# Alignment rows: shifted scores, a plain maximum, one exponential a row, and a row's differences on TensorE

**Profiler page.** The page is one execution under the profiler, slowest core; times in us unless marked ns, Lnnn a source line. Parts: engine busy times, 40 slices in busy tenths (PEclk is TensorE's granted clock), DMA queues, the critical chain, the costliest instruction groups (busy, mean ns, idle before and its releaser), DMA issues.

```text
span 642.8 us, 14076 instructions
## 1 busy us (share of the span) xinstructions
PE 373.1 (58%) x3595; PEld 326.1 (51%) x3595; DVE 448.4 (70%) x1539; ACT 394.3 (61%) x1176; POOL 303.5 (47%) x478
## 2 busy tenths in 40 slices
PE   3300000000004787877797767998888789999990
PEld 2200000000002565665566557887887789988990
DVE  4499999999957679899977745667656234343662
ACT  3266666665724888898888925556544446555650
POOL 1097979797923112132365440343454545444331
PEclk9999999999999988888888879899999989999996
DMA  5279855141664333352010010111222221214544
GB/s 113 48 143 179 150 109 106 21 87 35 150 153 130 101 116 116 113 150 73 18 35 27 30 47 14 34 48 43 52 59 64 72 58 56 59 53 117 150 131 114
DMA packets 113292, 54.26 MB, mean 84 GB/s; under 512 B 57102, under 2 KB 108942, under 8 KB 113061
## 3 DMA queue, kind: packets, MB, share of 16 engines
q1 hardware_dynamic: 103758, 43.49, 29.0%
q0 software_dynamic: 4320, 8.47, 4.0%
q10 hardware_dynamic: 5136, 1.41, 1.0%
HBM read 29.61 MB, written 24.19 MB: 84 GB/s over the span
## 4 chain that ended last, share of the span: by engine, by line
PE 34%; DVE 27%; issue 12%; ACT 10%; POOL 5%; DMA 5%; another core or an unknown queue 2%; SPq 1%; ACTq 1%; DVEq 1%; POOLq 0%
PE ps L859 18%; PE ps L869 7%; DVE D L1392 5%; POOL D L1213 3%; ACT sq L1071 3%; DVE D L1380 3%; DVE D L1402 2%; DVE ps L1371 2%; PE ps L781 2%; DMA D<-in_tok_x 2%; DVE mn L1525 2%; POOL D L1205 1%; PE ps L791 1%; PE ps L787 1%
## 5 line engine op out<-in xcount | busy, mean ns | idle before, releaser
L859 PE MATMUL ps<-xcol,wspace 128*128 128x128 f32 x1136 | 144.1, 281 | 20.5 <-ACT xcol L1103 15.9
L859 PEld LDWEIGHTS ps<-xcol,wspace 128*128 128x128 f32 x1136 | 134.7, 194 | 25.0 <-ACT xcol L1103 19.0
L1732 DVE TENSOR_TENSOR sq<-sq,ps 128x512 f32<-128x512 f32 x71 | 48.8, 687 | 86.9 <-PE ps L859 43.5
L1253 POOL DMA_INDIRECT xd_dram<-pay,slot x64 | 62.5, 977 | 94.2 <-ACT sq L1109 66.6
L1292 POOL DMA_INDIRECT y_dram<-ybuf,dest x71 | 69.9, 984 | 74.3 <-ACT ybuf L1117 49.5
L1213 POOL TENSOR_TENSOR D<-D 128x256 f32<-128x256 f32 x130 | 95.0, 733 | 0.0
L731 PE MATMUL ps<-zdiag,ones_f 32*128 32x32 f32 x2 | 0.6, 405 | 160.9 <-DVE zdiag L1448 160.9
L731 PEld LDWEIGHTS ps<-zdiag,ones_f 32*128 32x128 f32 x2 | 0.5, 304 | 161.2 <-DVE zdiag L1448 161.2
L1071 ACT ACTIVATE sq<-sq,mn 128x128 f32<-128x128 f32 x256 | 78.0, 393 | 0.0
L869 PE MATMUL ps<-wdn,sq 128*128 x568 | 77.0, 280 | 1.7 <-ACT ybuf L1117 1.6
L1109 ACT ACTIVATE sq<-ps 128x512 f32<-128x512 f32 x71 | 42.3, 596 | 52.6 <-PE ps L859 52.5
(11 more groups left out here) (223 smaller groups left out, 816.1 us busy)
## 6 DMA issues: line engine op xcount, KB each, us to landing
stage<-xd_dram SPq DMA_DIRECT2D x71, 65.0 KB
D<-th_dram SPq DMA_DIRECT2D x14, 208.0 KB, 5.0
g_dram<-D SPq DMA_DIRECT2D x14, 208.0 KB, 4.6
x_dram<-D SPq DMA_DIRECT2D x14, 208.0 KB, 4.7
wspace<-in_w_up SPq DMA_DIRECT2D x8, 256.0 KB, 3.9
wspace<-in_v_up SPq DMA_DIRECT2D x8, 256.0 KB, 4.8
wdn<-in_w_down SPq DMA_DIRECT2D x8, 256.0 KB, 5.1
out<-thf SPq DMA_DIRECT2D x8, 256.0 KB
```

The lines of the kernel that those rows point to most:

```text
L859: m = nc.tensor.matmul(ps[:, 3 + half, T * n:T * n + T], w[:, T * n:T * n + T], xcol[c % 2], start=True, stop=True)
L1253: pool.indirect_dma_start(xd_dram, bass.IndirectOffsetOnAxis(slot[:, q, j, k:k + 1], 0), pay[q % 3][:, k, j, :], None).then_inc(s_sc[2 * k ...
L1732: V_.tensor_tensor(hid[c % 2], act_up[c % 2], ps[:, 4, :], ALU.mult).then_inc(s_hid, 1)
```

**Old kernel.**

| what | value |
|---|---|
| time, median of 3 | 621.96 us (618.74 to 622.23) |
| span of the profiled execution | 642.8 us |
| busy over the span: PE, DVE, ACT, POOL | 58%, 70%, 61%, 47% |
| 100 to 120 us: PE, DVE, ACT, POOL busy | 0.00, 19.50, 13.87, 17.66 us |
| POOL L1213 (differences), 130 times | 95.0 us |
| POOL L1205 (gauge), 130 times | 39.9 us |
| DVE L1392 (scan of M), 130 times | 44.2 us |
| DVE L1402 (scan of XP), 130 times | 59.4 us |

**Task.**

```python
theta = jnp.einsum('bid,bjd->bij', zx, zy)
A = merged @ W_gap + b_gap[0]
# V[i,j] = theta[i-1,j-1] + logsumexp(V[i-1,j-1], V[i-1,j]+A, V[i,j-1]+A)
aln = jax.vmap(jax.grad(nw_value, argnums=0))(theta, A)
...
h = _L0_tok_ref(x, itok_BS_0_21, ...)
h = h + _L0_attn_ref(_layernorm(h, axis=-1), ...)
h = h + _L0_ffn_ref(_layernorm(h, axis=-1), ...)
```

**Change tried.** The scores are shifted once by -2A on ScalarE (four rows at a time, at least eight steps ahead), so the maximum from above is a plain `tensor_tensor` and the three exponentials need no bias and are one instruction. The differences are formed in PSUM: the identity times two views of the row before and one of the row itself, minus the identity times the gauge row, in one accumulation, in two banks used in turn. GpSimd keeps `gauge`.

```diff
+            def differences(s):
+
+                at = slot_before(s)
+                before, left, n, to = M[:, at, 0:H], M[:, at + 1, 0:H], N[:, s % RING, :], differences_of(s)
+                pe.wait_ge(s_row, s + 1)
+                need(pe, s_coef, s - 1)
+                nc.tensor.matmul(to[:, 0:2, :], eye_sb[:],
+                                 bass.AP(tensor=before.tensor, offset=before.offset, ap=[before.ap[0], [1, 2], [1, H]]),
+                                 start=True, stop=False)
+                nc.tensor.matmul(to[:, 2, :], eye_sb[:], left, start=False, stop=False)
+                pe.wait_ge(s_gauge, s + 1)
+                nc.tensor.matmul(to, less_eye[:],
+                                 bass.AP(tensor=n.tensor, offset=n.offset, ap=[n.ap[0], [0, 3], [1, H]]),
+                                 start=False, stop=True).then_inc(s_diff, 1)
...
+            for s in range(STEPS):
+                differences(s)
+            pe.wait_ge(s_coef, STEPS)
             pe.wait_ge(s_zd, 1)
-            pe.wait_ge(s_gap, 1)
...
-                nc.scalar.activation(w[:, 0, ::2], C3[:, k, 0, :], ACT.Exp, bias=n2a[:, 0:1]).then_inc(s_coef, 1)
-                nc.scalar.activation(w[:, 1:3, ::2], C3[:, k, 1:3, :], ACT.Exp).then_inc(s_coef, 1)
+                nc.scalar.activation(w[:, :, ::2], differences_of(s), ACT.Exp).then_inc(s_coef, 1)
+
+            def shift_costs(first):
+
+                k = SHIFTS.index(first)
+                if first == 0:
+                    act.wait_ge(s_first, 64)
+                if first == FIRST or first in range(ROWS, STEPS, ROWS):
+                    act.wait_ge(s_th[0 if first == FIRST else first // ROWS], 64)
+                rows = TH[:, first:SHIFTS[k + 1], :]
+                nc.scalar.activation(rows, rows, ACT.Identity, bias=n2a[:, 0:1]).then_inc(s_shift, 1)
...
+                    if e < ROWS and i * ROWS + e + AHEAD in SHIFTS[:-1]:
+                        shift_costs(i * ROWS + e + AHEAD)
...
-                pool.tensor_tensor(C3[:, k, :, :].rearrange("p (r d) c -> p r d c", d=2),
-                                   bass.AP(tensor=m.tensor, offset=m.offset, ap=[m.ap[0], [H + 1, 2], [1, 2], [1, H]]),
-                                   bass.AP(tensor=n.tensor, offset=n.offset, ap=[n.ap[0], [0, 2], [0, 2], [1, H]]),
-                                   ALU.subtract).then_inc(s_diff, 1)
...
-                    nc.vector.scalar_tensor_tensor(above(k), cells(M, at, 0, H), n2a[:, 0:1], row(M, at),
-                                                   ALU.add, ALU.max).then_inc(s_above, 1)
+                    nc.vector.tensor_tensor(above(k), cells(M, at, 0, H), row(M, at), ALU.max).then_inc(s_above, 1)
...
-                    dve.wait_ge(s_coef, 2 * (i * ROWS + k + 1))
+                    dve.wait_ge(s_coef, i * ROWS + k + 1)
...
-                    if s == 0:
-                        dve.wait_ge(s_first, 64)
-                    if s == FIRST or (k == 0 and i > 0):
-                        dve.wait_ge(s_th[i], 64)
+                    if s in SHIFTS:
+                        dve.wait_ge(s_shift, SHIFTS.index(s) + 1)
```

More of the change, by code:

```diff
@@ L25, in tower @@
     RING = 3 * ROWS
+    SPARE = 4 * ROWS
     NEG = -100000000.0
@@ L119, in tower @@
         PAIRS = 2 * (H + 1)
-        D = al("D", [128, 4 * H + 2 * RT * (H + 1) + PITCH * PAIRS + (STEPS + RING + 4 * ROWS) * H])
+        D = al("D", [128, 4 * H + 2 * RT * (H + 1) + PITCH * PAIRS + (STEPS + RING + SPARE) * H])
         at, parts = 0, []
-        for shape in ((2, 2 * H), (RT, H + 1), (RT, H + 1), (PITCH, PAIRS), (STEPS, H), (RING, H), (ROWS, 4, H)):
+        for shape in ((2, 2 * H), (RT, H + 1), (RT, H + 1), (PITCH, PAIRS), (STEPS, H), (RING, H), (SPARE, H)):
             size = 1
@@ L129, in tower @@
                          else part.rearrange("p (a c) -> p a c", c=shape[1]))
-        U, M, X, XP, TH, N, C3 = parts
-        free = D[:, at - (RING + 4 * ROWS) * H:at]
+        U, M, X, XP, TH, N, _ = parts
+        free = D[:, at - (RING + SPARE) * H:at]
         tokx = TH[0:V3, SKEW:SKEW + NB * T // H, :].rearrange("p a c -> p (a c)").bitcast(i32)
@@ L153, in tower @@
         uleft = al("uleft", [NV, 2, 2])
+        less_eye = al("less_eye", [128, 128])
         sums4 = al("sums4", [T, 4, NB])
@@ L258, in tower @@
         s_diff = sem("s_diff")
+        s_shift = sem("s_shift")
         s_coef = sem("s_coef")
@@ L380, in above, with differences_of, slot_before @@
             return ps[:, 7, H * (k % 2):H * (k % 2) + H]
+        def differences_of(s):
+            return ps[:, 6 * (s % 2), 0:3 * H].rearrange("p (a c) -> p a c", c=H)
+        def slot_before(s):
+            return slot_of(s // ROWS, s % ROWS)
         def weights_of(s):
-            bank = 1 + s % 6
+            bank = 1 + s % 5
             return ps[:, bank, 0:6 * H].rearrange("p (a c) -> p a c", c=2 * H)
@@ L504, in tower @@
                                                 for a, b in zip(LAST, LAST[1:]) for h in range(2))]
+        AHEAD = 8
+        bounds = (0, FIRST, *range(ROWS, STEPS + 1, ROWS))
+        SHIFTS = [at for lo, hi in zip(bounds, bounds[1:]) for at in range(lo, hi, 4)] + [STEPS]
         @block.sync
@@ L728, in _ @@
             nc.tensor.matmul(ps[:, 1, 0:E], raw_v[:], raw_m[:], start=True, stop=True).then_inc(s_small, 1)
+            def differences(s):
[11 more added lines that the diff above has]
+                                 start=False, stop=True).then_inc(s_diff, 1)
+            pe.wait_ge(s_gap, 1)
+            pe.wait_ge(s_thf, NQ)
+            pe.wait_ge(s_thr, NQ)
+            pe.wait_ge(s_wraw, 1)
+            for s in range(STEPS):
+                differences(s)
+            pe.wait_ge(s_coef, STEPS)
             pe.wait_ge(s_zd, 1)
-            pe.wait_ge(s_gap, 1)
             nc.tensor.matmul(ps[:, 0, 0:NB], ones_f[64:96, :], zdiag[64:96, :], start=True, stop=True).then_inc(s_zp, 1)
@@ L889, in _ @@
             pe.wait_ge(s_consts, 6)
-            pe.wait_ge(s_wraw, 1)
+            pe.wait_ge(s_wraw, 2)
             for n in STEPS_OF_ATTENTION:
@@ L946, in _ @@
             act.wait_ge(s_const, 16 * 10)
+            nc.scalar.activation(less_eye[:], eye_sb[:], ACT.Copy, scale=-1.0).then_inc(s_wraw, 1)
             nc.scalar.activation(below_sb[:], raw_below[:], ACT.Copy)
@@ L951, in _ @@
             act.wait_ge(s_init, 3)
-            ones, of_ones = ones_f[:, 0:H], ps[:, 1:7, 4 * H + 1]
+            ones, of_ones = ones_f[:, 0:H], ps[:, 1:6, 4 * H + 1]
             nc.scalar.activation(bass.AP(tensor=of_ones.tensor, offset=of_ones.offset,
                                          ap=[of_ones.ap[0], of_ones.ap[1], [2, H]]),
-                                 bass.AP(tensor=ones.tensor, offset=ones.offset, ap=[ones.ap[0], [0, 6], [1, H]]),
+                                 bass.AP(tensor=ones.tensor, offset=ones.offset, ap=[ones.ap[0], [0, 5], [1, H]]),
                                  ACT.Copy)
@@ L963, in coefficients @@
                 act.wait_ge(s_diff, s + 1)
-                nc.scalar.activation(w[:, 0, ::2], C3[:, k, 0, :], ACT.Exp, bias=n2a[:, 0:1]).then_inc(s_coef, 1)
-                nc.scalar.activation(w[:, 1:3, ::2], C3[:, k, 1:3, :], ACT.Exp).then_inc(s_coef, 1)
+                nc.scalar.activation(w[:, :, ::2], differences_of(s), ACT.Exp).then_inc(s_coef, 1)
[7 more added lines that the diff above has]
+                nc.scalar.activation(rows, rows, ACT.Identity, bias=n2a[:, 0:1]).then_inc(s_shift, 1)
+            for first in SHIFTS[:-1]:
+                if first < AHEAD:
+                    shift_costs(first)
             def copy_rows(i, end):
@@ L1206, in gauge @@
                                    ALU.add).then_inc(s_gauge, 1)
[L1208 to L1212, removed]
-                pool.tensor_tensor(C3[:, k, :, :].rearrange("p (r d) c -> p r d c", d=2),
-                                   bass.AP(tensor=m.tensor, offset=m.offset, ap=[m.ap[0], [H + 1, 2], [1, 2], [1, H]]),
-                                   bass.AP(tensor=n.tensor, offset=n.offset, ap=[n.ap[0], [0, 2], [0, 2], [1, H]]),
-                                   ALU.subtract).then_inc(s_diff, 1)
[L1218 to L1223, removed]
+            for s in range(STEPS):
+                gauge(s)
             for c in range(BLKS):
@@ L1444, in _ @@
             link(V_.tensor_scalar(tz[ends, :], yz[ends, :], -float(X0_BITS), LN2 / ONE, ALU.add, ALU.mult))
-            link(V_.scalar_tensor_tensor(mz[ends, :], tz[ends, :], n2a[ends, 0:1], M[ends, z, H:H + 1], ALU.add, ALU.add))
+            link(V_.tensor_tensor(mz[ends, :], tz[ends, :], M[ends, z, H:H + 1], ALU.add))
             dve.wait_ge(s_zl, 1)
```

**Effect.** The edit cost 0.86% of the run time.

The kernel with the change took 626.57 us (median of 7, 623.42 to 628.02) against 620.78 us before (median of 7 on the same chips): a ratio of 1.0086, 95% interval 1.0064 to 1.0108. It is slower by 0.9%, some 5.3 us by this ratio and 5.8 us by the two medians.

A forecast was written before the change was run, and what follows sets the result against it. The prediction took VectorE to set the pace of each alignment row: 622 us, minus 8 us for the cheaper maximum, plus 2 us for TensorE's slow stretches, gave 616 us, range 604 to 646 us.

The forecast's parts named there:

- VectorE bounds the row, and a plain maximum saves 0.06 us: Alignment row: VectorE's four gapless instructions set 1.01 us; maximum from 0.26 to about 0.20 us, row to about 0.95 us.
- 130 rows give 8 us: Alignment stage, 130 rows in five blocks: 0.06 us saved in each row, 8 us in all.
- Taking the differences from GpSimd gives little: Alignment row: GpSimd loses its 0.73 us differences but works about a row ahead of VectorE, so little gain alone.
- ScalarE's shifts are no load on the path: Alignment row, ScalarE: two exponentials become one plus a quarter of a shift, adding nothing to the path.
- the stage at 44 to 185 us: Where the change acts: the alignment stage, placed from about 44 to 185 us of the profile.
- 2 us for TensorE at its slow level: First rows and after idle turns between blocks: 5 rows in each of five blocks, about 0.1 us lost each, 2 us.
- The estimates of 0.80 and 1.43 us a row for TensorE: TensorE's three added f32 products per alignment row: about 0.80 us fast, fitting beside a 0.95 us row; 1.43 us slow, not.
- The strongest way to the other side: TensorE slow for 65 alignment rows, 1.43 instead of 0.95 us: 31 us lost, about 645 us; slower by over 1%: 0.36.

**Why the prediction was wrong.**

The prediction was that the change would take the time down by 6 us, to 616 us: 8 us saved on VectorE and 2 us lost to TensorE. The time went up, from 620.78 to 626.57 us. The loss has two causes. ScalarE, which now shifts the scores, waits for a transfer early and holds up exponentials that were ready; with those requests moved later, the time fell by 1.0% (6 us). And TensorE's new work runs at its slow level behind every idle turn between blocks; with TensorE kept occupied there, the time fell by 0.8% (5 us). In the stage the two cost 12.7 us, more than the 7.9 us saved.

**VectorE bounds the row, and a plain maximum saves 0.06 us: right.** The maximum went from 0.265 to 0.210 us (medians) and the steady row from 1.01 to 0.96 us.

**130 rows give 8 us: close, but in part by luck.** Only some twenty steps of a block are steady, and they gave 1.0 us a block (block 3, 20.2 to 19.2 us, with both costs taken away), 5 us in five blocks. Another 4 us came from the first five steps of each block, which the prediction had not counted apart (block 3: the first three fell from 2.41 to 1.96 us, the next two from 2.11 to 1.69 us).

**Taking the differences from GpSimd gives little: right, for the steady row.** With GpSimd forming the differences and the rest of the change kept, the row was 0.96 us as well. In the whole kernel it was less than nothing as the clock stood: with row 11's scores asked for late in both, the time was 620.98 us with TensorE forming the differences and 618.00 us with GpSimd.

**ScalarE's shifts are no load on the path: this step failed.** The prediction weighed the shift by its duration, a quarter of one a row (0.51 us for four rows), and left out its wait. VectorE had waited for a transfer at the row that used it; now ScalarE waits, eight rows sooner, and the exponentials of rows 1 and 2 stand behind it. The scores of row 11 were ready at 40.5 us; before, VectorE used them at 41.2 us and did not wait. Now VectorE stood 6.3 us. The prediction also put the stage at 44 to 185 us, while it runs from 30.7 to 176.5 us: the rows in which the stall falls were outside what it looked at. With that request moved from eight rows ahead to two, and row 15's to five, the step between rows 4 and 5 went from 7.35 to 1.56 us and the ratio from 1.0086 to 1.0022; with the requests for rows 26 and 30 moved as well it was 0.9985. Nothing of TensorE's work was changed in that pair. Part of what came back was TensorE's clock all the same: it stood 4.8 us in the stall, and the four steps behind it were 1.37 to 1.50 us, and 0.96 us without the stall.

**2 us for TensorE at its slow level: this term was mis-sized.** In blocks 2 to 5 it cost 6.1 us: 98.0 us for their rows in the changed kernel, 92.0 us once 12 unused products kept TensorE occupied between the blocks (ratio 1.0004 instead of 1.0086). The prediction had 5 rows a block at 0.1 us, trusting the slack ahead of the weights; it was two or three rows a block that cost 0.4 to 0.6 us each. The estimates of 0.80 and 1.43 us a row for TensorE were close (it ran at 0.77 and 1.49 us); once the slack was used, the rows went at TensorE's own pace. The granted clock was 0.51 from 70 to 75 us, the 1.2 GHz level, after 3.4 us without work, and 1.00 from 75 us. The Trainium skill, TensorE: Matmul & The Clock Gate, Part 1, says that an idle array falls back to half rate and returns to full rate after sustained work; the trace agrees with that. The strongest way to the other side, half of the rows at the slow level and about 645 us, had a right mechanism and the wrong extent: there were 14 slow steps of 125.

The sum as measured, in the stage: blocks 2 to 5 were 2.0 us shorter than before (98.0 against 100.0), block 1 was 7.0 us longer and the turns between blocks 0.2 us shorter in all; that is 4.8 us more, plus a start 0.5 us later. With both costs taken away the stage was 7.9 us shorter than before and the time 0.78% below it (interval 0.48% to 1.08%). So a gain near the predicted one was there to be had, but not in this kernel. The two costs nearly add: against the changed kernel's stage, moving the requests for both transfers took off 7.4 us, the unused products between the blocks 6.7 us, and both 12.7 us; what is missing is about the new wait of 1.5 us for row 11's scores. In the whole times the two together brought 1.6%, where the products alone brought 0.8% and the requests 1.0%.

Left open: why the two repairs together bring 4.8 us of time for 7.9 us of stage, of which about 2 us are the later start and the wait for stored rows. In the profiled executions the kernel with both repairs spent 3.5 us more behind the last scan of `M` than the changed kernel (444.1 against 440.6 us), but single executions of one kernel differ by as much, and no run isolated it. A kernel with the stall at row 11 repaired and another of 6.8 us in its place (28 unused products begun too late, ahead of row 0) took 615.88 us, against 615.26 us without that stall; the stage of one profiled execution is no full account of the time.

**What to carry to other kernels.**

When a change moves a wait from one engine to another, ask what stands behind it in the new engine's stream, and when the awaited transfer is issued: an operation put ahead "in good time" is early only if its input is there. Work given to an engine that is otherwise idle must be priced at its slow level at every restart, and compared with the pace of the loop there; here the slack ahead of the weights did not cover it, and two or three rows a block were each about half a microsecond too slow. And before an engine is relieved, look at whether the next stage ever waits for it: here GpSimd still fitted beside the faster row.

**What the runs showed of the hardware.**

- A two-input maximum of 128 x 64 f32 took 0.210 us in the changed kernel, and the same maximum with a per-partition scalar added first 0.265 us before (medians of 130 each), both written to PSUM.
- The slow level does not always begin with the first product behind a gap. At 98.35 us, after 3.4 us idle, the changed kernel's first product ran fast (0.49 us for its two passes, against 0.80 us at 68.39 us) and only the next ones ran slow, its 192-column product 0.95 us:

```profile
98.35 0.49 PE L751 MATMUL ps<-D,eye_sb 128*128 128x128 f32 x2 [3.38 <-DVE D L1428]
...
98.89 0.95 PE L756 MATMUL ps<-D,less_eye 128*128 128x192 f32 x2
```

- The granted clock that the profile lists for the first part of the changed kernel's stage does not fit the durations there. The window below reads 1.00, yet the 192-column products in it took 0.95 us, as at 0.51, until about 47 us; in such a stretch the level is read from the durations.

```profile
30.00:47.00 17.00, 10.48 (x41) 10.03 (x42) 7.88 (x30) 5.59 (x20) 2.90 (x9) 1.00 0.59 128
```
